# v projected for two units at a time, by matmuls that move 512 weight columns, in a retention and feed-forward kernel

**Profiler page.** How to read it: one execution, slowest core, us unless ns; L and a number is a source line. 1 busy time by engine, 2 the same in 40 slices (tenths; PEclk the granted TensorE clock), 3 DMA queues, 4 the chain that set the end, 5 groups by cost and what they waited for, 6 DMA issues and landing times.

```text
span 2910.6 us, 51524 instructions; the slowest of 8 cores (2907.3 to 2910.6 us)
## 1 busy us (share of the span) xinstructions
PE 2859.4 (98%) x16840; PEld 1456.6 (50%) x16840; DVE 1954.0 (67%) x3500; ACT 689.7 (24%) x1159; POOL 981.4 (34%) x1019
## 2 busy tenths in 40 slices
PE   6899999999999999999999999999999999999999
PEld 3555444444466644444456654444445665444444
DVE  5675665577567677757747777767764867665664
ACT  2212330033022243024102233203401223411420
POOL 4542105143114445434303434434311343531320
PEclk9888999999999999999999999999999999999999
DMA  9796777866840135864780015676576012476465
GB/s 273 157 165 128 200 253 253 281 199 209 250 126 30 40 138 187 252 214 176 241 274 24 16 65 181 221 225 212 184 247 194 2 39 83 154 220 202 153 196 188
DMA packets 170928, 498.62 MB, mean 171 GB/s; under 512 B 35504, under 2 KB 42032, under 8 KB 161968
## 3 DMA queue, kind: packets, MB, share of 16 engines
q1 hardware_dynamic: 123104, 409.23, 44.4%
q0 software_dynamic: 42528, 53.58, 8.2%
q10 hardware_dynamic: 5040, 32.51, 2.8%
HBM read 443.80 MB, written 89.13 MB: 183 GB/s over the span
## 4 chain that ended last, share of the span: by engine, by line
PE 94%; DVE 3%; issue 1%; DMA 1%; POOL 0%; DVEq 0%; SPq 0%; POOLq 0%
PE pb L1688 34%; PE pb L1889 23%; PE pb L1583 14%; PE pb L1574 7%; PE pb L1778 6%; PE pb L1859 4%; PE pb L1629 1%; PE pb L1645 1%; PE pb L1592 1%; PE pb L1602 1%; PE pb L1618 1%; DVE sb_st L1038 1%; DVE sb_ha L1129 1%; DVE sb_xn L1080 1%; DMA sb_ring<-s_gs 0%
## 5 line engine op out<-in xcount | busy, mean ns | idle before, releaser
L1688 PE MATMUL pb<-sb_xn,sb_ring 128*128 128x512 bf16 x2688 | 609.5, 379 | 0.0
L1688 PE MATMUL pb<-sb_sums,sb_ring 128*128 128x512 bf16 x2016 | 463.9, 379 | 1.4 <-DMA sb_ring<-s_gs 1.4
L1688 PEld LDWEIGHTS pb<-sb_xn,sb_ring 128*128 128x128 bf16 x2688 | 262.5, 98 | 314.3 <-issue 1.0
L798 POOL TENSOR_TENSOR sb_sc<-sb_sc 128x512 f32<-128x512 f32 x168 | 213.3, 1270 | 382.3 <-DVE sb_sc L1331 382.0
L1688 PEld LDWEIGHTS pb<-sb_sums,sb_ring 128*128 128x128 bf16 x2016 | 196.8, 98 | 239.3 <-issue 2.3
L742 POOL TENSOR_TENSOR sb_ha<-sb_ha 128x384 bf16<-128x384 f32 x128 | 127.8, 998 | 553.5 <-DVE sb_ha L1129 553.4
L1889 PE MATMUL pb<-sb_ring,sb_ha 128*128 128x512 bf16 x1344 | 311.8, 379 | 0.2
L1889 PE MATMUL pb<-sb_ring,sb_sums 128*128 128x512 bf16 x1344 | 293.5, 379 | 0.0
L1129 DVE SCALAR_TENSOR_TENSOR sb_ha<-sb_ha,sb_g,pb 128x128 f32<-128x128 f32 x512 | 177.0, 346 | 173.4 <-PE pb L1602 133.2
L1240 DVE SCALAR_TENSOR_TENSOR sb_xt<-pb,sb_xt 128x512 f32<-128x512 f32 x212 | 140.7, 688 | 201.2 <-PE pb L1889 185.2
L1583 PE MATMUL pb<-sb_xn,sb_ring 128*128 128x512 bf16 x1024 | 241.5, 390 | 0.0
(11 more groups left out here) (131 smaller groups left out, 3936.6 us busy)
## 6 DMA issues: line engine op xcount, KB each, us to landing
sb_ring<-s_gs SPq DMA_DIRECT2D x168, 896.0 KB, 6.3
sb_ring<-s_n SPq DMA_DIRECT2D x70, 1024.0 KB, 7.7
sb_ring<-s_d SPq DMA_DIRECT2D x40, 1024.0 KB, 9.2
sb_xt<-xq SPq DMA_DIRECT2D x76, 512.0 KB, 7.6
sb_xt<-x SPq DMA_DIRECT2D x50, 512.0 KB, 10.5
out<-sb_xt POOLq DMA_DIRECT2D x48, 512.0 KB, 7.9
s_gs<-sb_sums ACTq DMA_DIRECT2D x24, 896.0 KB, 7.5
sb_sc<-xq SPq DMA_DIRECT2D x24, 512.0 KB, 10.7
```

Of the source, the lines that this page charges most:

```text
L798: e.tensor_tensor(low[unit], mix[unit], snap[unit][j % 2], ALU.subtract).then_inc(p_ev, 1)
L1688: m = e.matmul(pb[b][:], wt[:, o:o + 128], x[:, 512 * kc:512 * (kc + 1)], start=k < 2 and kc == 0, stop=k > 4 and kc == 3, skip_group_chec ...
```

**Starting point.**

| what | value |
|---|---|
| time, median of 3 runs (lowest to highest) | 2894.57 us (2893.96 to 2896.14) |
| the profiled execution's own time | 2912.18 us |
| its span, slowest core (all cores) | 2910.6 us (2907.3 to 2910.6) |
| TensorE matmul busy | 2859.4 us, 98% |
| VectorE, ScalarE, GpSimd busy | 1954.0, 689.7, 981.4 us |
| chain that ended last: TensorE's share | 94% |
| of it, v projection (L1574) | 7% |
| of it, q and k projections (L1583) | 14% |
| 920 to 1000 us (second sequence's retention): TensorE busy | 80.00 of 80.00 us, clock 1.00 |
| 120 to 240 us (first sequence's retention): TensorE busy | 120.00 of 120.00 us, clock 0.81 |
| 800 to 1040 us: all waits of TensorE | 1.3 us for L1068, 0.6 us for L1099 (VectorE) |

**Task.**

```python
xn = layernorm(x)                                  # x: 32 x 2048 x 1024
q, k, v = xn @ wq.T, xn @ wk.T, xn @ wv.T          # 16 heads of 64
scores = einsum('bhid,bhjd->bhij', q, k) * D       # D[i, j] = gamma_h ** (i - j) for i >= j, else 0
y = einsum('bhij,bhjd->bhid', scores, v)
y = (y - mean) * rsqrt(var + 1e-5) * gn_w + gn_b   # per head, over time and the head's 64
out = x + y @ wo.T + (silu(xn @ wg.T) * (xn @ wu.T)) @ wd.T
```

**Patch.** In all units but the first chunk's of the first sequence, a half i of unit u is no longer the two token tiles 2i and 2i + 1 of the unit's own four heads (256 weight columns). It is one token tile, 2(g % 2) + i with g = u % 4, for the eight heads of two units (512 weight columns). So the even unit of two projects token tiles 0 and 1 for both, the odd one tiles 2 and 3. v lies in two sets of four tiles of 512 columns. The state product waits for all four copies of the two units, and in `retention(s, p)` with p % 4 = 1, p > 1, it is issued after the inner product instead of first.

```diff
-        vt = [ht(37, 2), ht(39, 2), ht(41, 2)]
+        vt = ((41, 42, 24, 25), (37, 38, 39, 40))
+        def v_rows(p, b):
+            return ht(vt[p // 4 % 2][b])[:, 128 * (p % 4):128 * (p % 4) + 128]
...
             def evac_v(s, u, i):
                 ug = NU * s + u
                 e.wait_ge(v_pe, 2 * ug + i + 1)
-                e.activation(vt[ug % 3][:, 512 * i:512 * (i + 1)], pb[i][:], AF.Copy).then_inc(v_ev, 1)
+                of = vt[u // 2 % 2]
+                if ug < 4:
+                    out = ht(of[2 * i], 2).rearrange("p (t n) -> p t n", t=2)[:, :, 256 * (u % 2):256 * (u % 2) + 256]
+                    e.activation(out, pb[i][:].rearrange("p (t n) -> p t n", t=2), AF.Copy).then_inc(v_ev, 1)
+                else:
+                    e.activation(ht(of[2 * (u % 2) + i]), pb[i][:], AF.Copy).then_inc(v_ev, 1)
...
             def proj_v(s, u, i):
                 c, g = divmod(u, 4)
                 w = proj_w("v", s, g // 2)
+                if s > 0 or c > 0:
+                    mt = 2 * (g % 2) + i
+                    for kc in range(8):
+                        m = e.matmul(pb[i][:], xn_at(c, kc)[:, 128 * mt:128 * (mt + 1)],
+                                     w[:, 512 * kc:512 * (kc + 1)], start=kc == 0, stop=kc == 7)
+                    m.then_inc(v_pe, 1)
+                    return
                 for t in range(2):
...
             def ret_kv(s, p):
-                v = vt[(pg // 2) % 3]
+                e.wait_ge(v_ev, 4 * (pg // 4) + 4)
                 for b in range(4):
+                    v = v_rows(p, b)
                     m = e.matmul(pb[4][:, 128 * b:128 * (b + 1)], ktm[p % 2][:, 128 * b:128 * (b + 1)],
-                                 v[:, 256 * b + 128 * (p % 2):256 * b + 128 * (p % 2) + 128],
-                                 start=True, stop=True)
+                                 v, start=True, stop=True)
...
             def retention(s, p):
-                if 1 <= p <= NP:
+                late = p % 4 == 1 and 1 < p < NP
+                if 1 <= p <= NP and not late:
                     ret_kv(s, p - 1)
                 if p >= 2:
                     ret_cross(s, p - 2)
...
                     ret_t(s, p)
                 if p >= 2:
                     ret_inner(s, p - 2)
+                if late:
+                    ret_kv(s, p - 1)
                 if p < NP:
                     ret_s(s, p)
```

More of the change, by code:

```diff
@@ L1624, in ret_inner @@
                 e.wait_ge(s_ev, 2 * pg + 2)
-                v = vt[(pg // 2) % 3]
                 for b in range(4):
+                    v = v_rows(p, b)
                     for hh in range(2):
-                        o = 256 * b + 128 * (p % 2) + 64 * hh
-                        m = e.matmul(pb[7][64 * hh:64 * hh + 64, 128 * b:128 * (b + 1)], v[:, o:o + 64],
+                        m = e.matmul(pb[7][64 * hh:64 * hh + 64, 128 * b:128 * (b + 1)], v[:, 64 * hh:64 * hh + 64],
                                      at[p % 2][hh][:, 128 * b:128 * (b + 1)],
```

**Outcome.** Change in run time: +0.33%.

The changed kernel takes 2903.45 us (median of 8 runs), the kernel before 2893.95 us (8 runs on the same chip): 9.5 us more, ratio 1.0033 with a 95% interval of 1.0023 to 1.0043. The prediction was 2899.5 us, with a range of 2893 to 2906.

The account below looks back on a forecast made before the run. TensorE was taken to set the time, its chain of waits 94% TensorE. Terms -2.4 + 4.5 + 2.9 + 1 = 6.0 us, taken as 5 us, gave 2899.5 us, 0.17% more; range 2893 to 2906 us.

Parts of the forecast that it names:

- the likeliest outcome by the chances (0.50): Whole kernel: time within 0.2% of before, chance 0.50; slower by over 0.2% had 0.42, faster by over 0.2% 0.08.
- The matmuls save almost nothing: v projection on TensorE: 16 matmuls of 512 take 3.46 us against 3.49, saving about 2.4 us over 60 units.
- Pair 1's product has nothing to hide behind: State product of pair 1, not moved: 0.95 us exposed in three of four sequences, 2.9 us lost.
- the first sequence's doesn't count: Pair 1 of the first sequence: its exposed wait costs nothing, as it lies where TensorE waits for data anyway.
- A moved product loses 0.16 us to the copy: 28 late cases: product would come at 958.52 but starts near 958.68 after ScalarE's copy, 4.5 us lost in all.
- 0.2 us for handover and weights: Moved state product: starts 0.1 us of handover and 0.1 us for its weights after the copy's end at 958.49.
- VectorE adds 1 us in all: VectorE's state update starts 0.5 to 0.9 us later; its queue lacks slack in units carrying the next chunk's normalization: 1 us.
- From 6.0 down to 5 us because the handover may be shorter: Total of the terms: 6.0 us of loss lowered to 5 us for a possibly shorter handover, giving 2899.5 us.

**Why the prediction was right in its direction and range, and too low by nearly half.**

The forecast was a small loss, 5 us, at 2899.5 us; measured were 9.5 us, at 2903.45 us, inside the range. It is 0.33% more, while the likeliest outcome by the chances (0.50) was a change within 0.2%. The main cause is the new dependency of the state product on the copies of the second unit, in the two forms that the kernel gives it: a product moved behind the inner product in 28 cases (7 in each sequence), and a bare wait in pair 1, a sequence's second pair, where it wasn't moved. The wide matmuls themselves are a little faster. Per retention stage of sequences 2 to 4, from the end of one feed-forward stage to the first long block of the next, it is 224.03 us before and 226.69 us after, and by runs that leave out or add one part at a time:

| part | us in a stage | how measured |
|---|---|---|
| wide projection | -0.61 | the wide projection without the new waits or the move, 223.42 |
| state product moved, seven times: order, and VectorE later | +1.38 | the same with the order, 224.80 (in the kernel before alone: 225.37, +1.34) |
| seven waits behind moved products | +0.73 | with only pair 1's wait taken away, 225.53 |
| wait at pair 1 | +1.16 | the changed kernel, 226.69 |

- **The matmuls save almost nothing: right.** The forecast was 2.4 us over the four sequences, from 3.49 us for 32 matmuls of 256 columns and 3.46 for 16 of 512. After, v takes 3.45 us, and alone the wide form shortens a stage by 0.61 us, 2.4 us over four. The weight loads, fewer by 960, were hidden already. By the Trainium skill, TensorE: Matmul & The Clock Gate, "Wait — 56ns, not 53.3ns?", each matmul has a fixed cost of about 2.5 ns beside its columns; an estimate from that page is 16 times 2.5 = 40 ns in a unit, and this trace, 3.49 against 3.45 us, agrees.
- **Pair 1's product has nothing to hide behind, three times 0.95 us: right, a little small.** The timeline has 1.09 us more in spite of the shorter v, and with this wait alone taken away the stage is 1.16 us shorter. That the first sequence's doesn't count, as TensorE waits for data there anyway, the runs speak against: with this wait alone taken away, in the first sequence too, the median span of single cores was 4.8 us lower, and four times 1.16 is 4.6. As the product comes first behind the v projection, the copy (0.60 us) and both handovers are exposed, and the next group starts 0.33 us after the product instead of 0.22.
- **A moved product loses 0.16 us to the copy: the step that failed.** The sum placed the product at 958.52 by subtracting its own 0.22 us from the starts of the other groups, and so took the order to be free. It cost 0.23 us, in two halves, and one of them was in no term. The order alone, in the kernel before and with nothing to wait for, lengthens the five groups from 1.44 to 1.55 us: 0.11 us in each of 28 cases, 3.1 us. Three of the groups work on the full array (128*128) and two on half of it, one on 128*64, the other on 64*128; in the old order TensorE changes shape three times up to the next projection, in the new one four times. With the product moved only among full-width groups the 1.44 us stayed. The Trainium skill, TensorEngine Tiling (Array Packing), "Tiling Modes", states that changing the tiling mode drains TensorE; the traces agree, with 0.11 us for the additional change. The wait for the copy is the other 0.11 us, where 0.16 was forecast: the product starts 0.14 us after the copy's end (943.81 to 943.95), and the sum had 0.2 us for handover and weights.
- **VectorE adds 1 us in all: too small.** The state update starts later and with it the copies of k behind it in VectorE's queue. The order alone raised a stage by 1.34 us, of which 0.8 is TensorE's; the remaining 0.5 to 0.6 us, an estimate of some 2 us over four sequences, goes with VectorE. It shows in TensorE's wait for a k copy, 0.6 us before and 1.3 with the order alone, while the wait for the normalization's parameters falls by 0.3 us.
- **From 6.0 down to 5 us because the handover may be shorter: right in itself.** It was shorter, 0.14 us instead of 0.2, and the wait 0.05 us less, 1.4 us over 28. But the order's 3.1 us and VectorE's second microsecond were missing on the other side, so that taking the lower number moved the forecast away from the measured 9.5 us. That it stayed in the range owes something to errors of both signs.

The sum from the runs, four stages of -0.61 + 1.38 + 0.73 + 1.16 = 2.66 us, is 10.6 us; measured were 9.5 on the slowest core. The median span of single cores (over all executions, of those cores with a mean granted clock of 0.997 or more) went from 2889.3 to 2900.1 us, 10.8 us more, and it follows the sum in the other runs too: -2.2 us with the wide projection alone (four times -0.61 is -2.4) and +5.4 with the order alone (four times 1.34 is 5.4). So the first sequence loses about as much as a later one, and the slowest core shows 1 us less of it: in the kernel before it lies 2.6 us above the median core of its execution, in the changed kernel 1.4 us. The first sequence itself wasn't taken apart.

A run that moved the product behind the scores, where neither the order nor the copy costs anything (1.45 us for the groups), shows both sides. On cores that kept their clock a stage took 225.8 us, 0.9 us less than in the changed kernel, though TensorE's wait for VectorE had grown from 1.28 to 1.74 us. On others the granted clock fell behind that wait, to 0.50 for some microseconds, and the stage of one of them took 227.47 us. So the place of the product trades TensorE's order against VectorE's lateness, and the clock decided which way it came out.

**What to carry to other kernels.**

Wider matmuls at the same number of columns gain only the small fixed cost of each (0.04 us of 3.49 here, where the weight loads are hidden), so ask first what data they make later, and put a price on each consumer that now waits. When a group of matmuls is moved to hide a wait, count how often TensorE's tile shape changes in the new order (0.11 us for one more change here), and place it beside groups of its own shape. And follow what the moved result releases: a queue on another engine that had slack in most units can return the delay in the few where it has none. When a change of a few microseconds is judged by the slowest core, look at the median core as well: here the two tell the loss as 9.5 and 10.8 us.

**What the runs showed of the hardware that was not expected.**

- A change between full-width (128*128) and half-size (128*64 or 64*128) groups costs about 0.1 us: four full-width matmuls take 0.22 us to the next full-width group, and 0.33 us to a half-size one (941.17 to 941.50 us with the order alone). Behind a wait 0.33 us stands before a full-width group too (806.89 to 807.22 us, pair 1 of the changed kernel), so the price of the shape is read from a run without waits.
- TensorE's clock can fall after a short wait in a busy stage, on one core and not on another. In the run with the product behind the scores, core 1 waited 1.74 us and then worked through groups of small matmuls; from 899 us the granted clock was 0.65, and 0.50 from 900 to 902 us, which is 1.2 GHz instead of 2.4, and matmuls of 512 columns came every 0.43 us instead of 0.22. Core 6 waited the same 1.74 us at the same place and kept 1.00, as did the changed kernel with a wait of 1.28 us. The Trainium skill, TensorE: Matmul & The Clock Gate, "Part 1: The HAM clock gate", has these two as the levels of its table, 1.2 GHz as the throttled one that activity releases; the trace agrees with 0.50 and 1.00.
